# Decoder stack, one core: row statistics of the mixer in fewer dependent steps, and its first two turns dealt anew on three engines

## The edit

It has five parts.

- `stats(g)` keeps only the two operations that give rr. A new `more_stats(g)` does the five that give gain and shift for the residual; for the first two groups it stands behind `decay_logs(0)` in POOL's order, for the later ones right behind `stats`. `stats_by` and `more_by` say at which `stat_step` each is done.
- DVE's prologue: `scale_un(0)` ahead of `low_piece(0)`; the four small constants (L1161 to L1167) behind `low_piece(3)`; `normal(1)` ahead of `low_piece(4)`; both `gate_z` of tile 0 and `normal(2)` earlier.
- ACT's prologue: `square_bc(0)` ahead of `high_piece(2)`, `high_piece(4)` ahead of both `keep_xs`, `tanh_z(0, 1)` ahead of `high_cum(0)`, and `scale_x(0)` at its end.
- PE's prologue: `project(0, 4)` ahead of `running(0)`. The fillers of `turn_un(1)` (7) and `running(0)` (7) go, `project(0, 0)` has 12 in place of 9, and `project(0, 2)` has 4.
- The mixer's end: the planner holds the bank of `mix_out(13)` 12 units longer, and in turn 16 DVE does `add_state(14)` ahead of `add_mixed(13)`.

```diff
-    def claim(self, w, key, name, count):
+    def claim(self, w, key, name, count, longer=0):
...
-        self.free[at] = self.now + after
+        self.free[at] = self.now + after + longer
...
+        def stats_by(g):
+            return 2 * g + 2 if g < 2 else 7 * g + 2
+        def more_by(g):
+            return 5 * g + 9 if g < 2 else 7 * g + 7
...
-                if i < 2:
-                    keep_busy(bank, (14, 7)[i])
+                if i == 0:
+                    keep_busy(bank, 14)
...
-                if i == 0 and n == 0:
-                    keep_busy(bank, 9)
+                if i == 0 and n in (0, 2):
+                    keep_busy(bank, (12, 0, 4)[n])
...
-                if i == 0:
-                    keep_busy(bank, 7)
                 w.wait_ge("dt_step", 7 * i + 7)
...
-                bank = banks.claim(w, ("out", k), "x_mixed", k + 1)
+                bank = banks.claim(w, ("out", k), "x_mixed", k + 1, 12 if k == NT - 3 else 0)
...
             turn_un(1)
+            project(0, 4)
             running(0)
-            project(0, 4)
...
-                w.wait_ge("stat_step", 10 * group_of(i) + 10)
+                w.wait_ge("stat_step", stats_by(group_of(i)))
...
             normal(0)
+            scale_un(0)
             low_piece(0)
-            scale_un(0)
             low_uT(0)
+            low_piece(1)
+            a_stats(1)
+            low_piece(2)
+            dt_raw(0)
+            low_piece(3)
             w.wait_ge("consts", 8)
             e.tensor_copy(upto_r[:], upto[:]).then_inc(sig("mixer_consts"), 1)
...
-            low_piece(1)
-            a_stats(1)
-            low_piece(2)
-            dt_raw(0)
-            low_piece(3)
+            normal(1)
             low_piece(4)
-            normal(1)
             scale_bc(0)
             scale_un(1)
+            gate_z(0, 0)
+            low_uT(1)
             low_cum(0)
-            low_uT(1)
+            gate_z(0, 1)
...
             spread_cum(0, 0)
+            normal(2)
             spread_cum(0, 1)
-            normal(2)
             turned_bc(0)
-            gate_z(0, 0)
...
                 if i == NT:
+                    add_state(m - 1)
                     add_mixed(k - 1)
-                    add_state(m - 1)
                 if i == 1:
-                    gate_z(0, 1)
                     mask_pair(0)
...
-                w.wait_ge("stat_step", 10 * group_of(i) + 10)
+                w.wait_ge("stat_step", more_by(group_of(i)))
...
             high_piece(1)
+            square_bc(0)
             high_piece(2)
-            square_bc(0)
             high_piece(3)
...
             log_dt(0)
+            high_piece(4)
             keep_xs(0, 0)
-            high_piece(4)
             keep_xs(0, 1)
-            scale_x(0)
             tanh_z(0, 0)
             high_uT(1)
+            tanh_z(0, 1)
             high_cum(0)
             shape_cum(0)
-            tanh_z(0, 1)
+            scale_x(0)
             scale_x(1)
...
             def stats(g):
                 _, rr, _, _, tmp, _, var, half = stat_rows(g)
...
+                e.tensor_scalar(tmp, var, 1.0 + EPS, EPS * EPS, ALU.mult, ALU.add).then_inc(sig("stat_step"), 1)
+                w.wait_ge("stat_step", stats_by(g) - 1)
+                e.tensor_tensor(rr, tmp, half, ALU.pow).then_inc(sig("stat_step"), 1)
+
+            def more_stats(g):
+                r1, _, gain, shift, tmp, mean, var, half = stat_rows(g)
+                n = more_by(g) - 7
                 w.wait_ge("stat_step", n + 2)
+                e.tensor_scalar(tmp, var, EPS, 1.0, ALU.add, ALU.mult).then_inc(sig("stat_step"), 1)
                 w.wait_ge("stat_step", n + 3)
+                e.tensor_tensor(r1, tmp, half, ALU.pow).then_inc(sig("stat_step"), 1)
                 w.wait_ge("stat_step", n + 4)
+                e.tensor_scalar(gain, r1, 1.0, 1.0, ALU.add, ALU.mult).then_inc(sig("stat_step"), 1)
+                e.tensor_tensor(tmp, mean, r1, ALU.mult).then_inc(sig("stat_step"), 1)
                 w.wait_ge("stat_step", n + 6)
+                e.tensor_scalar(shift, tmp, -1.0, 1.0, ALU.mult, ALU.mult).then_inc(sig("stat_step"), 1)
...
             stats(1)
             root_bc(0)
             decay_logs(0)
+            more_stats(0)
+            more_stats(1)
...
                     stats((i + 2) // TPB + 1)
+                    more_stats((i + 2) // TPB + 1)
...
                     stats(2)
+                    more_stats(2)
```

More of the change, by code:

```diff
@@ L2344, in diagonal, with stat_rows @@
                                 channel_multiplier=slope).then_inc(sig(name), 1)
+            def stat_rows(g):
+                b, first, end = groups[g]
+                r1, _, rr, gain, shift, tmp = (a_rs[b % 2][:, n, first:end] for n in range(6))
+                mean, var = a_mv[b % 2][:, first:end, 0], a_mv[b % 2][:, first:end, 1]
+                return r1, rr, gain, shift, tmp, mean, var, mhalf[:, 0:end - first]
             def stats(g):
[L2347 to L2350, removed]
+                _, rr, _, _, tmp, _, var, half = stat_rows(g)
+                b = groups[g][0]
                 w.wait_ge("a_moments", g + 1)
@@ L2354, in stats @@
                     w.wait_ge("x_scaled", TPB * (b - 1))
-                e.tensor_scalar(r1, var, EPS, 1.0, ALU.add, ALU.mult).then_inc(sig("stat_step"), 1)
-                w.wait_ge("stat_step", n + 1)
-                e.tensor_tensor(r1, r1, half, ALU.pow).then_inc(sig("stat_step"), 1)
+                e.tensor_scalar(tmp, var, 1.0 + EPS, EPS * EPS, ALU.mult, ALU.add).then_inc(sig("stat_step"), 1)
[4 more added lines that the diff above has]
+                n = more_by(g) - 7
                 w.wait_ge("stat_step", n + 2)
-                e.tensor_tensor(tmp, r1, r1, ALU.mult).then_inc(sig("stat_step"), 1)
+                e.tensor_scalar(tmp, var, EPS, 1.0, ALU.add, ALU.mult).then_inc(sig("stat_step"), 1)
                 w.wait_ge("stat_step", n + 3)
-                e.tensor_tensor(tmp, tmp, var, ALU.mult).then_inc(sig("stat_step"), 1)
+                e.tensor_tensor(r1, tmp, half, ALU.pow).then_inc(sig("stat_step"), 1)
                 w.wait_ge("stat_step", n + 4)
-                e.tensor_scalar(r2, tmp, EPS, 1.0, ALU.add, ALU.mult).then_inc(sig("stat_step"), 1)
-                w.wait_ge("stat_step", n + 5)
-                e.tensor_tensor(r2, r2, half, ALU.pow).then_inc(sig("stat_step"), 1)
+                e.tensor_scalar(gain, r1, 1.0, 1.0, ALU.add, ALU.mult).then_inc(sig("stat_step"), 1)
+                e.tensor_tensor(tmp, mean, r1, ALU.mult).then_inc(sig("stat_step"), 1)
                 w.wait_ge("stat_step", n + 6)
-                e.tensor_tensor(rr, r1, r2, ALU.mult).then_inc(sig("stat_step"), 1)
-                e.tensor_scalar(gain, r1, 1.0, 1.0, ALU.add, ALU.mult).then_inc(sig("stat_step"), 1)
-                e.tensor_tensor(shift, mean, r1, ALU.mult).then_inc(sig("stat_step"), 1)
-                w.wait_ge("stat_step", n + 9)
-                e.tensor_scalar(shift, shift, -1.0, 1.0, ALU.mult, ALU.mult).then_inc(sig("stat_step"), 1)
+                e.tensor_scalar(shift, tmp, -1.0, 1.0, ALU.mult, ALU.mult).then_inc(sig("stat_step"), 1)
             def root_bc(i):
@@ L2407, in hide_before @@
                 n = 0
-                w.wait_ge("stat_step", 10)
+                w.wait_ge("stat_step", stats_by(0))
                 for g, rows in enumerate(far_rows):
```

## The computation

```python
x = x + mamba3_forward(_layernorm(x), ...)
# in mamba3_forward(u, ...), EPS = 1e-05:
u_n  = layer_norm(u, ln_w, ln_b)
proj = u_n @ in_proj_w.T            # z (1024), x (1024), B (128), C (128), dt (16)
B, C = rms_norm(B, bnorm_w), rms_norm(C, cnorm_w)
dA   = softplus(dt + dt_bias) * -exp(A_log)
y    = ssd_chunked(x, dA, B, C, CHUNK) + x * D
return u + (y * silu(z)) @ out_proj_w.T
```

## The kernel as it stood

| quantity | value |
|---|---|
| median of 3 runs | 1087.4 us (1086.09 to 1088.72) |
| the profiled execution's own time | 1088.0 us |
| its span, first to last instruction | 1086.2 us |
| PE busy | 1038.8 us, 96% of the span |
| DVE, ACT, POOL busy | 841.2, 638.6, 482.5 us |
| mean granted TensorE clock | 0.997 of full speed |
| PE busy in the first 12.6 us, the next 18.7, the next 32.7 | 7.75, 14.47, 30.17 us |

### Its profile

How to read it: one execution, slowest core, us unless ns; L and a number is a source line. 1 busy time by engine, 2 the same in 40 slices (tenths; PEclk the granted TensorE clock), 3 DMA queues, 4 the chain that set the end, 5 groups by cost and what they waited for, 6 DMA issues and landing times.

```text
span 1086.2 us, 15352 instructions
## 1 busy us (share of the span) xinstructions
PE 1038.8 (96%) x5175; PEld 775.0 (71%) x5175; DVE 841.2 (77%) x1595; ACT 638.6 (59%) x1241; POOL 482.5 (44%) x735
## 2 busy tenths in 40 slices
PE   7899999999999999999999999999898999999898
PEld 6777788788877888776566788877676666666544
DVE  6687766776777767756988868776888978978975
ACT  5643444434433443336566558764569889888784
POOL 7335324443243323524888652005554644635521
PEclk9999999999999999999999999999999999999999
DMA  8300000000000000207210027410001111112122
GB/s 289 121 1 1 1 1 2 1 1 1 1 1 1 1 2 1 81 1 305 80 40 2 1 87 277 150 49 1 1 6 24 42 34 41 39 34 52 34 56 75
DMA packets 46445, 52.46 MB, mean 48 GB/s; under 512 B 32544, under 2 KB 33568, under 8 KB 44064
## 3 DMA queue, kind: packets, MB, share of 16 engines
q1 hardware_dynamic: 46368, 51.49, 14.8%
HBM read 39.92 MB, written 4.19 MB: 41 GB/s over the span
## 4 chain that ended last, share of the span: by engine, by line
PE 62%; DVE 20%; POOL 7%; issue 6%; ACT 5%; DMA 0%; DVEq 0%; POOLq 0%; ACTq 0%
PE bank L451 47%; PE bank L459 4%; PE bank L549 3%; PE bank L942 3%; DVE cum_h L1064 2%; DVE y L1100 1%; PE bank L540 1%; DVE prod L1564 1%; DVE state L1115 1%; DVE ctx_lo L1313 1%; PE bank L530 1%; ACT cum_s L1860 1%; DVE wgt L1072 1%; ACT zs L1836 1%; DVE y L1097 1%
## 5 line engine op out<-in xcount | busy, mean ns | idle before, releaser
L451 PE MATMUL bank<-win_hi,a_uT_hi 128*128 128x512 f32 (+1 forms) x320 | 126.9, 396 | 5.8 <-DVE win_lo L1015 3.1
L451 PE MATMUL bank<-win_lo,a_uT_hi 128*128 128x512 f32 (+1 forms) x320 | 120.2, 376 | 0.0
L451 PE MATMUL bank<-win_hi,a_uT_lo 128*128 128x512 f32 (+1 forms) x320 | 119.9, 375 | 0.0
L1845 ACT ACTIVATE ex<-bank 128x16 f32<-128x16 f32 (+1 forms) x16 | 3.0, 190 | 140.0 <-PE bank L503 140.0
L2450 POOL TENSOR_TENSOR y<-y,off 128x512 f32<-128x512 f32 x24 | 38.1, 1586 | 103.8 <-DVE off L1085 103.8
L451 PEld LDWEIGHTS bank<-win_hi,a_uT_hi 128*128 128x128 f32 x320 | 60.7, 190 | 19.6 <-issue 3.9
L451 PEld LDWEIGHTS bank<-win_lo,a_uT_hi 128*128 128x128 f32 x320 | 60.8, 190 | 12.6 <-issue 2.4
L451 PEld LDWEIGHTS bank<-win_hi,a_uT_lo 128*128 128x128 f32 x320 | 60.5, 189 | 11.5
L549 PEld LDWEIGHTS bank<-xs,wgt 128*128 128x128 f32 x512 | 61.6, 193 | 6.6 <-issue 5.7
L451 PE MATMUL bank<-wq,eT 128*128 128x512 f32 x128 | 58.8, 602 | 6.5 <-ACT eT L2189 6.5
L451 PE MATMUL bank<-f,fqT_next 128*128 128x512 fp8e4 (+1 forms) x312 | 64.0, 362 | 0.0
(11 more groups left out here) (363 smaller groups left out, 3198.1 us busy)
## 6 DMA issues: line engine op xcount, KB each, us to landing
wchunk<-w_in SPq DMA_DIRECT2D x32, 256.0 KB, 6.3
stage<-f_in SPq DMA_DIRECT2D x3, 1408.0 KB, 6.2
x<-x_in SPq DMA_DIRECT2D x16, 256.0 KB, 6.1
land<-win_in SPq DMA_DIRECT2D x4, 1024.0 KB, 7.1
wq<-ctxT_in SPq DMA_DIRECT2D x4, 1024.0 KB, 6.3
out<-x SPq DMA_DIRECT2D x16, 256.0 KB, 2.0
ctx<-ctx_in SPq DMA_DIRECT2D x3, 1024.0 KB, 4.8
first_stage<-f_in SPq DMA_DIRECT2D x2, 1408.0 KB, 13.3
```

The costliest lines, as they stand in the source:

```text
L451: made = e.matmul(bank, a, b, start=start and n == 0, stop=stop and n == len(pairs) - 1)
```

## Expected

PE was taken as the bound, busy 96% of the span, with time won only where it idles. Prologue 5.4 plus mixer's end 0.5 gave 5.9 off 1088.0: 1082.1, median 0.6 lower, 1081.5; range 1079.6 to 1084.4.

## Measured

The kernel needs nearly the same time, 0.42% less.

Six runs of the changed kernel took 1083.14 us (median; 1081.27 to 1086.37), six of the kernel before 1088.01: a ratio of 0.9958, 95% interval 0.9940 to 0.9975. The profiled execution took 1083.64 us with a span of 1081.3, against 1088.0 and 1086.2. The forecast was 1081.5 with a range of 1079.6 to 1084.4, so the time lies in that range, but above the narrower range of the forecast itself (1080.5 to 1082.7).

What follows compares the result with a forecast made beforehand.

Steps and rivals of the forecast that it cites:

- `project(1, 1)` starts after 36: Sign of being wrong, in PE's prologue; the forecast start was about 34.1 in place of 39.53, 5.4 us earlier.
- First tile: Prologue: earlier rr and `scale_un(0)` ahead of `low_piece(0)` let `project(0, 0)` start at 10.9, not 12.68; gain 1.8 us.
- Weight pieces: Prologue, ACT and DVE: piece 1 split on landing, so `low_piece(2)` and `low_piece(3)` start 2.0 us earlier each; bounds 0 and 2.3.
- POOL in the prologue: `stats(1)` steps held until 18.4 and 21.5; `normal(1)` at 21.9 against 28.08, 6.2 us earlier, POOL no longer ending the wait.
- piece 4: Prologue transfer: issued 2.3 us earlier, lands near 20; `project(0, 4)` then starts at 25.0, before 31.5, 6.5 us earlier.
- Rival B: Prologue: piece 4 lands no earlier than ACT took it before (23.04); turn 1 is 2.3 later, 1083.8 us; chance 0.12.
- The clock: PE, start of turn 1: one fall to half clock, as before, no difference; bounds 1.6 us won or lost.
- rival A: Prologue: one more fall of PE's clock where fillers went; costs 1.6 us, gain 4.3, 1083.1 us; chance 0.12.
- Three fewer POOL steps in the three later groups: POOL's statistics in later turns: steps of 0.3 us each lie in POOL's idle time.
- The mixer's end: Tile 15: `add_state(14)` first on DVE lets `off_product(15, 0)` start earlier; 0.5 us taken, between 0 and 0.7.
- Rival E: Turn 1: without fillers PE stays at half clock; with 18 such us the time is 1090.5 us; chance 0.04.
- The rule on transposes: PE, 30.3 to 34.1 us: transposes don't count as clock activity like matmuls, so a second fall is likelier; sum 4.3, not 5.9.

Runs made afterwards that it cites:

- s5: The changed kernel with the transfers of three small rows (dvec, bw, cw) issued behind piece 6, not ahead of piece 4; 1081.00 us, ratio to before 0.9940.
- s4: The changed kernel with nine fillers (18 matmuls) put ahead of `project(0, 4)`; 1082.82 us, ratio to before 0.9959.
- s1: The kernel before with only the three later groups' row statistics in seven steps in place of ten; 1085.65 us, ratio to before 0.9985.
- s2: The changed kernel with the ten old statistics steps given back to the three later groups; 1084.44 us, ratio to before 0.9972.
- s10: The changed kernel with the three small rows behind piece 6, plus eight fillers (sixteen matmuls) ahead of `decay(0, 0)`; 1080.06 us, ratio to before 0.9926.
- after: The changed kernel with all five parts, against the kernel before; 1083.14 us, ratio 0.9958.

## Afterwards

### Why the prediction was right, and where it was not

The time is inside the range, and the forecast median was 1.6 us too low. The total is right by luck: it hides two misses that partly cancel, 3.8 us too much in the prologue and 2.3 too little in later turns, and 0.5 appears in later stages that nothing in the prediction speaks of. By the prediction's own signs its account of the prologue is wrong: it named as one of them that `project(1, 1)` starts after 36 (it started at 38.24), as another that the low clock takes more than 6 us, where one stretch of about 3.2 us was forecast in the first 60 (there were two, 6.8 us together).

- **First tile** (1.8): 1.35. The new rr was there on time; the 28 fillers ahead of the transposes took 5.88 us and not 5.08, and the projection followed. As said above, that is chance between executions and not the change.
- **Weight pieces** (2.0): `low_piece(2)` 1.3 earlier and `low_piece(3)` 1.6. `low_piece(1)` started at 11.88, as ACT had the split ready only then, and took 2.74 in place of 2.29.
- **POOL in the prologue** (`normal(1)` at 21.9 without a wait): 22.06, right, and both prices are near, 18.99 and 22.02 for the two held steps (18.4 and 21.5). The Trainium skill ("SBUF — State Buffer", Who interferes with whom) says that a DVE instruction with two inputs in SBUF contends with GpSimd's reads. The trace agrees: the power of `stats(1)` took 2.95 us beside `low_piece(3)`, and the same power in `more_stats(1)`, at 29.07, away from any `low_piece`, took 0.87.
- **The step that failed: piece 4.** "Piece 4's transfer waits for `low_piece(1)`, now 2.3 earlier, so it lands near 20." It was issued 1.3 earlier, took 8.3 us where it had taken 5.4, and landed at 22.98. The wrong assumption is that a transfer keeps its time when it is issued earlier: the rows ahead of it were still landing until 18.7, and I had not looked at them. Rival B named the transfer and the time (`project(0, 4)` near 27.3, found 27.35), but not what lengthens it. s5 shows that the three rows do at this issue time, and with them moved `project(0, 4)` and `project(1, 1)` come within 0.7 us of the forecast.
- **The clock.** "I price one such fall there, as before": there were two, and by rival A's price that is 1.6. (The words "each time behind a stretch in which it was mostly idle" misread the rows: PE was busy for 1.9 of the 3.4 us ahead of the first fall and for 4.3 of the 6.6 ahead of the second.) With B and A together the sum reads 5.9 - 2.3 - 1.6 = 2.0, of which 0.5 is the end: 1.5 for the prologue, against 1.6 found. I had given the two rivals a chance each and none to both, though a later piece 4 makes PE idle longer ahead of `project(0, 4)`, and with that idle time filled (s4) the fall there is gone: they are not independent.
- **The other failed step: "Three fewer POOL steps in the three later groups (0.3 each) lie in POOL's idle time."** The size was near (0.9 against 1.14), the place was wrong: they lie on the path in turns 6 and 10, where they gave 1.15 us each time; s1 gained by them alone, and s2 lost them.
- **The mixer's end** (0.5): 0.5 between the profiles, 0.1 to 0.5 where one stretch of low clock starts within 7 us, and nothing that can be seen where it comes later.
- **Rival E, slower:** no. The low clock took two stretches of 3.4 us before turn 2 and none of the 18 us of work that it wanted.
- **The rule on transposes:** "most of what PE does from 30.3 to 34.1 is transposes. By that rule the second fall is likelier". There was a second fall, but at 27.0, behind 2.1 us of idle time and ahead of the stretch that the sentence speaks of, so it does not decide that rule. In s10 filling the idle stretch by 16 matmuls takes a fall away, with the transposes behind them as they were.

### What to carry to other kernels

A statistic's chain on a little-used engine is free only if nothing is queued behind it on that engine that another waits for: look at what it delays, not at how busy it is. Before a transfer is counted as landing early, list all that is issued ahead of it on its queue, small rows too, and when that lands: the old time from issue to landing holds for the old moment of issue. When a reordering gains nothing, look for a second wait that ends at the same time: here neither of two edits was worth anything that the runs could tell, and both together 2 us. And a start in one profile carries chance of a us or more (here the first 28 fillers, and each fall of the clock), so a lead is read between two points of one profile.

### What the runs showed of the hardware

Three small rows, 8 KB and twice 0.5 KB, issued 4 to 6 us ahead of a 1 MB transfer, lengthened it from 6.4 (s5, issued at 14.98) to 8.3 us (after, issued at 14.65). Behind the same rows, but issued at 15.96, the transfer took 5.4 us and landed 1.6 us earlier than in after.

The number of low-clock stretches changes between executions of one and the same program. Of 49 runs of the kernel before with a mean granted clock of 0.998, 0.997 or 0.995 (18, 23 and 8; two more had 0.994 and 0.992), the mean times are 1086.4, 1088.1 and 1089.9 us: 1.7 to 1.8 us from one level to the next. In the profiled executions these levels go with one, two and three stretches of 3.4 us. Five of the six runs of after had 0.994 or 0.995, so its third stretch is usual and costs it some of its gain. A lead read from one profile is therefore not the gain in the median: s4 doubled the one and left the other.
